# A recommender tower on eight cores: Gram matmuls in alternating halves, and one-time work put ahead of the first rows

### What does this kernel compute?

```python
e = stack([tbl_n[ids[:, n]] for n in range(26)], axis=1)   # 2048 x 26 x 64, gathered
x = layer_norm(dense @ Wd.T, gd, bd)                        # 2048 x 128
y = layer_norm(einsum('bnd,ed->bne', e, Ws), gs, bs)        # 26 x 128 for each row
y = layer_norm(einsum('bne,pn->bep', y, Wsi), gsi, bsi)     # 128 x 32
T = concatenate([x[:, None], swapaxes(y, 1, 2)], axis=1)    # 33 x 128
Z = einsum('bnd,bmd->bnm', T, T)                            # Gram matrix of each row
out = layer_norm(Z[:, TRIL_I, TRIL_J] @ Wl.T, gl, bl)[:, :384]   # 528 pairs -> 512, layer norm
h = relu(concatenate([out, dense], axis=1) @ W_top1 + b_top1)
h = relu(h @ W_top2 + b_top2)
y = h @ W_top3
```

### What does the change do?

Within `pair`, successive matmuls go to the lower and the upper 64 partitions of the output in turn, where before eight in a row went to the same 64; the reading patterns of `move` follow. The load of w1 no longer waits for the first gathers. The fold (`fold_weights`, `sum_wl`, `centre_fold`) comes ahead of the x matmuls and the first rows; `dense_hidden_const` and both `dense_hidden` come between the first and the second step, with their readers on ScalarE.

```diff
--- before.py
+++ after.py
@@
                 cut = wl_part(k)
                 sp.dma_start(wl[:, cut, :], wl_pairs[:, cut, :]).then_inc(wl_in[k], 16)
 
+            sp.dma_start(w1[:, :, :], w_top1).then_inc(w1_in, 16)
             sp.wait_ge(gathered[0], 16 * STREAMS * chunk(0)[2])
-            sp.dma_start(w1[:, :, :], w_top1).then_inc(w1_in, 16)
             sp.dma_start(picks[:, :, :], picks_in_blocks).then_inc(picks_in, 16)
             sp.wait_ge(gathered[2], 16 * STREAMS * chunk(2)[2])
             sp.dma_start(w2[:, :, :], w_top2).then_inc(w2_in, 16)
@@
                         pe.wait_ge(gram_read, 2 * s)
                     else:
                         pe.wait_ge(xsum_read, 1)
-                rows = slice(DUO * PR * h, DUO * PR * (h + 1))
                 for g in range(DG):
                     m = columns(s, h).start // DUO + g
-                    if g == DG - 1 and moves_ahead(s):
+                    at_g, half = divmod(DG * h + g, 2)
+                    rows = slice(DUO * PR * half, DUO * PR * (half + 1))
+                    if at_g == DG - 1 and half == 0 and moves_ahead(s):
                         pe.wait_ge(regrouped, 2 * moves_ahead(s))
-                    last = pe.matmul(gram_ps[rows, g, :] if g < DG - 1 else gram_last[rows, :], items[:, m, Z0:Z0 + DUO * PR],
-                                     items[:, m, 0:GRAM], start=True, stop=True)
+                    last = pe.matmul(gram_ps[rows, at_g, :] if at_g < DG - 1 else gram_last[rows, :],
+                                     items[:, m, Z0:Z0 + DUO * PR], items[:, m, 0:GRAM], start=True, stop=True)
                 last.then_inc(paired, 1)
 
             def move(k):
@@
                             k0 = X + DUO * JJ * block + r
                             pick = ident[:, rows] if block == 0 else picks[:, block - 1, STEP_B * (DUO * h + r):STEP_B * (DUO * h + r + 1)]
                             out = moved[PR * quarter:PR * (quarter + 1), 0:n, begin:begin + STEP_B * len(steps)].rearrange(
-                                "p j (t h g r) -> p h r t g j", h=STREAMS, g=DG, r=DUO)[:, h, r]
+                                "p j (t g h r) -> p h r t g j", h=2, g=DG, r=DUO)[:, h, r]
                             pe.matmul(out, pick, gram[:, slots, :, k0:k0 + DUO * (n - 1) + 1:DUO], start=block < Q,
                                       stop=block >= Q or block == 0, skip_group_check=True)
-                        out = moved_s[:, begin:begin + STEP_B * len(steps)].rearrange("p (t h g r) -> p h r t g", h=STREAMS, g=DG,
+                        out = moved_s[:, begin:begin + STEP_B * len(steps)].rearrange("p (t g h r) -> p h r t g", h=2, g=DG,
                                                                                      r=DUO)[:, h, r]
                         last = pe.matmul(out, ident[:, rows], gram[:, slots, :, ONE], start=True, stop=True)
                 last.then_inc(blocks_moved, 1)
@@
             pe.matmul(u_ps[:, 0:D], ws_c[:, :], ws_c[:, 0:D], start=True, stop=True).then_inc(form_done, 1)
             pe.wait_ge(wsi_ready, 1)
             pe.matmul(moved_ps[:, 0:PR], ones[0:N, :], wsi_c[0:N, 0, :], start=True, stop=True).then_inc(wbar_done, 1)
+            pe.wait_ge(fold_ready, 1)
+            fold_weights(range(JJ))
             pe.wait_ge(wd_ready, 1)
             x_ps = z_ps[0][:, :, :].rearrange("p b q -> p (b q)")[:, 0:B]
             for f in range(FC):
@@
             pe.matmul(z_ps[1][:, :, :].rearrange("p b q -> p (b q)")[:, 0:B], ones[:, :], x_sq[:, :], start=True,
                       stop=True).then_inc(x_summed, 1)
             apply_form(0)
-            pe.wait_ge(fold_ready, 1)
-            fold_weights(range(JJ))
+            pe.wait_ge(late_in, 16)
+            pe.wait_ge(w1_in, 16)
+            dense_hidden_const(range(H1C))
             pe.wait_ge(wsi_ready, 2)
             compress(0)
+            dense_hidden(0)
             pe.wait_ge(ws_g_ready, 1)
             pe.wait_ge(bias_row_in, 16 * STREAMS)
             pe.wait_ge(sums_ready, 1)
             pe.wait_ge(x_ready, 3)
             pe.matmul(xsum_ps, ones[:, 0:1], items[:, :, X:X + DUO], start=True, stop=True).then_inc(xsum_done, 1)
+            dense_hidden(1)
             pe.wait_ge(x_std, 1)
             for s in range(1, STEPS):
                 transpose(s)
@@
                 project(s - 1, 0)
                 project(s - 1, 1)
                 compress(s)
-                if s == 1:
-                    pe.wait_ge(late_in, 16)
-                    pe.wait_ge(w1_in, 16)
-                    dense_hidden_const(range(H1C))
-                if s in (2, 3):
-                    dense_hidden(s - 2)
                 if s == QUARTERS + 1:
                     pairs_ready(0)
                     pe.wait_ge(wl_ready, JJ)
@@
             act.wait_ge(consts_set, 1)
             act.wait_ge(pair_g_ready, 2)
             act.activation(table_sd[:, :], eps[:, :], ACT.Sqrt)
-            for jj in range(0, JJ // 2):
+            for jj in range(JJ):
                 sum_wl(jj)
+            centre_fold()
 
             act.wait_ge(x_done, 1)
             x_ps = z_ps[0][:, :, :].rearrange("p b q -> p (b q)")[:, 0:B]
@@
             act.activation(x_sd[:, :], z_ps[1][:, :, :].rearrange("p b q -> p (b q)")[:, 0:B], ACT.Sqrt, bias=eps[:, :],
                            scale=1.0 / E).then_inc(x_std, 1)
             std_emb(0)
-            for jj in range(JJ // 2, JJ):
-                sum_wl(jj)
-            centre_fold()
+            add_const()
             copy_u(0)
+            read_dense(0)
             copy_xsum()
+            read_dense(1)
             for s in range(1, STEPS):
                 copy_emb_t(s)
                 if s in (3, 5, 7):
@@
                 std_z(s - 1, 1)
                 copy_u(s)
                 if s == 1:
-                    add_const()
                     scale_w1(0)
                     scale_w1(1)
                     scale_w1(2)
-                if s in (2, 3):
-                    read_dense(s - 2)
                 if s == QUARTERS + 2:
                     read_pairs(0, 0)
                     read_pairs(0, 1)
@@
                 last = dve.tensor_copy(form[cut, cut], u_ps[cut, 0:D])
             last.then_inc(form_ready, 1)
 
-            dve.wait_ge(x_in, 32)
-            centre(wd[:, :, :], wd[:, :, :], means[:, 1 + PAIRS:1 + PAIRS + FC], E, 2).then_inc(wd_ready, 1)
-
             dve.wait_ge(late_in, 16)
             dve.tensor_tensor(fold[:, :, :], part("fold_b").rearrange("p (j m) -> p j m", m=SUMS),
                               part("fold_g").rearrange("p (j m) -> p j m", m=SUMS), ALU.mult).then_inc(fold_ready, 1)
+
+            dve.wait_ge(x_in, 32)
+            centre(wd[:, :, :], wd[:, :, :], means[:, 1 + PAIRS:1 + PAIRS + FC], E, 2).then_inc(wd_ready, 1)
+
             centre(ws_g[:, :], part("ws_t2"), means[:, 0:1], E, 4).then_inc(prep, 1)
             dve.wait_ge(prep, 7)
             for h in range(STREAMS):
```

### What did one profiled run look like?

One profiled execution on the slowest core, in us unless ns is written; L12 is line 12 of the kernel. 1 busy time (PEld: TensorE's weight loads), 2 busy tenths in 40 slices (PEclk: granted clock), 3 DMA queues, 4 the chain that ended last, 5 costly groups with the idle time before them and its releaser, 6 DMA issues.

```text
span 145.2 us, 2576 instructions; the slowest of 8 cores (138.4 to 145.2 us)
## 1 busy us (share of the span) xinstructions
PE 107.2 (74%) x1006; PEld 80.3 (55%) x1006; DVE 62.7 (43%) x138; ACT 53.2 (37%) x139; POOL 59.1 (41%) x65
## 2 busy tenths in 40 slices
PE   0023599829987866994673869839989699999974
PEld 0012382315973755684272629735976478988952
DVE  1759928605804803550860327007605862070250
ACT  0008124932683640563343044024633651303302
POOL 0579838568657545645726645730110000002000
PEclk9999999986999999999999599987999999999999
DMA  3894149111015101001001001000000000000000
GB/s 100 186 286 151 27 125 336 46 26 18 19 28 161 18 18 31 12 18 27 18 14 25 11 18 32 18 14 5 0 0 5 0 7 0 5 0 2 5 0 0
DMA packets 3555, 6.57 MB, mean 45 GB/s; under 512 B 1171, under 2 KB 1430, under 8 KB 3414
## 3 DMA queue, kind: packets, MB, share of 16 engines
q1 hardware_dynamic: 1446, 4.12, 9.1%
q0 software_dynamic: 1664, 1.71, 6.2%
q10 hardware_dynamic: 432, 0.58, 1.4%
HBM read 6.39 MB, written 0.00 MB: 44 GB/s over the span
## 4 chain that ended last, share of the span: by engine, by line
PE 29%; DMA 25%; POOL 20%; issue 10%; another core or an unknown queue 8%; ACT 3%; DVE 2%; DVEq 0%; ACTq 0%
DMA emb<-in_table,idx 23%; POOL emb L327 20%; PE z_ps L388 5%; PE gram_ps L404 4%; PE form_ps L441 3%; PE top_ps L464 2%; DMA ids_sb<-in_ids 2%; PE moved_ps L428 2%; PE z_ps L464 2%; PE form_ps L362 2%; PE u_ps L441 1%; PE end_ps L441 1%; ACT emb_t L605 1%; PE u_ps L375 1%
## 5 line engine op out<-in xcount | busy, mean ns | idle before, releaser
L327 POOL DMA_INDIRECT emb<-in_table,idx x52 | 52.3, 1005 | 39.4 <-DMA emb<-in_table,idx 25.5
L858 DVE TENSOR_TENSOR prod<-form_ps,emb 128x384 f32<-128x384 f32 (+1 forms) x8 | 4.7, 591 | 43.8 <-PE form_ps L362 43.8
L388 PE MATMUL z_ps<-u_sb,ws_z 128*128 128x512 f32 x32 | 17.5, 669 | 1.4 <-DVE items L901 1.2
L362 PE MATMUL form_ps<-form,emb_t 128*128 128x128 f32 x52 | 10.4, 353 | 7.4 <-ACT emb_t L605 6.8
L404 PE MATMUL gram_ps<-items 128*64 128x65 f32 x224 | 14.7, 225 | 0.7 <-DVE items L901 0.7
L339 POOL TENSOR_TENSOR sq_sum<-pair_sq 128x128 f32<-128x128 f32 x2 | 0.9, 452 | 34.8 <-ACT pair_sq L663 34.8
L404 PEld LDWEIGHTS gram_ps<-items 128*64 128x64 f32 x224 | 13.4, 137 | 2.7 <-DVE items L901 1.2
L375 PEld LDWEIGHTS u_ps<-wsi_w,emb_s 128*128 128x128 f32 x64 | 9.5, 190 | 9.1 <-DVE emb_s L884 5.6
L362 PEld LDWEIGHTS form_ps<-form,emb_t 128*128 128x128 f32 x52 | 8.5, 246 | 9.6 <-ACT emb_t L605 8.8
L375 PE MATMUL u_ps<-wsi_w,emb_s 128*128 128x192 f32 (+4 forms) x64 | 10.8, 311 | 3.1 <-DVE emb_s L884 2.0
L891 DVE TENSOR_REDUCE z_sum<-z_sq 128x16 f32<-128x512 f32 x16 | 10.6, 682 | 2.0 <-ACT z_sq L628 1.6
(11 more groups left out here) (139 smaller groups left out, 184.9 us busy)
## 6 DMA issues: line engine op xcount, KB each, us to landing
wl<-in_wl_pairs SPq DMA_DIRECT2D x5, 256.0 KB
w<-in_w_top SPq DMA_DIRECT2D x1, 1280.0 KB
emb<-in_table,idx POOLq DMA_INDIRECT x52, 3.7
w<-in_w_top SPq DMA_DIRECT2D x1, 512.0 KB
front_sb<-in_front SPq DMA_DIRECT2D x1, 508.0 KB
picks<-in_picks SPq DMA_DIRECT2D x1, 384.0 KB, 7.9
dense<-in_dense_t ACTq DMA_DIRECT2D x1, 256.0 KB
late_sb<-in_late ACTq DMA_DIRECT2D x1, 179.0 KB
```

The source lines that it names most:

```text
L327: pool.indirect_dma_start(emb[:, t, j, h, :], None, table, bass.IndirectOffsetOnAxis(ap=idx[:, k:k + 1], axis=0)).then_inc(gathered[s], 16)
L362: last = pe.matmul(form_ps[:, a, :, :].rearrange("p h d -> p (h d)"), emb_t[s % 2][:, a, :], form[:, :], start=True, stop=True)
L388: pe.matmul(z, ws_z[:, h, :], u_sb[s % 2][h][:, :, :].rearrange("p b q -> p (b q)"), start=True, stop=True).then_inc(z_done, 1)
```

### How long did it take before?

| | before |
|---|---|
| time, median of 3 runs | 147.58 us |
| profiled execution, time | 147.04 us |
| span of the slowest core (3) | 145.2 us |
| spans of cores 0 to 3 | 144.0, 142.8, 141.6, 145.2 us |
| spans of cores 4 to 7 | 139.5, 139.4, 139.6, 138.4 us |
| granted TensorE clock, all cores | 0.951 to 0.965 |
| TensorE busy | 107.2 us (74%) |
| GpSimd, VectorE, ScalarE busy | 59.1, 62.7, 53.2 us |
| Gram matmuls (L404 into gram_ps), busy | 14.7 us in all |
| chain that ended last | PE 29%, DMA 25%, POOL 20%, issue 10% |

### What was expected?

Gathers were taken to bound the kernel up to 78 us, then TensorE. The sum 147.6 - 3.4 (Grams) - 1.2 (early w1) = 143.0 became 143.4 us, as gathers beside w1 may land later; 8 in 10 between 141.3 and 146.3 us.

### Faster or slower?

New time over old: 0.966, so faster.

The changed kernel takes 142.20 us (median of 4 runs, 141.87 to 142.42); the kernel before has 147.94 us over its now 4 runs. The medians differ by 5.7 us. The ratio is 0.966, 95% interval 0.962 to 0.970, which is about 5.0 us less. The profiled execution took 141.87 us, its slowest core 140.0 us from first to last instruction.

A forecast was written before the change was run, and what follows sets the result against it.

The forecast's parts named there:

- Gathers set the pace up to 78 us, TensorE behind them, and the Grams of the last four steps lie on the path.: On the slowest core TensorE waits for gathers up to 78 us, then sets the end, with hardly a gap after 96 us.
- Alternating halves overlap as the quarters of the move do.: Gram matmuls, 0.88 ns a column one after another, would run about two at a time like the move's, 0.42 ns.
- A step costs 0.95 us, so 3.4 us in all.: A step's Gram matmuls fall from 1.83 to about 0.95 us; over the last four steps, 4 x 0.85 = 3.4 us.
- The load of w1 makes two waits for gathers long; I take back 1.2 of 2.5 us.: Two early waits, 3.98 and 3.38 us against 2.44 us; w1 issued some ten us earlier moves the gathers up 1.2 us.
- The moved fold and layer one count nothing, as steps 2 to 4 wait for gathers.: Steps 0 and 1 come about 3 us later; steps 2 to 4 lose that work but wait for gathers: nothing counted.
- The strongest way to a slower end.: Halves do not overlap, and w1 delays first gathers and rows by 4 us for good: 151 us; slower by over 1%, 0.04.

### Why was the prediction right, and where it was off?

**The outcome.** Forecast were 143.4 us with a range of 141.3 to 146.3 us, measured are 142.2 us. There are two shown causes. The main one, by the medians, is that Gram matmuls now run two at a time: this edit alone took 147.31 us to 144.56 us, 2.75 us less (ratio 0.983, 0.974 to 0.992). The second is that the load of w1 no longer falls on the gathers: this edit alone took 147.31 us to 145.66 us, 1.65 us less (0.984, 0.973 to 0.996). The two ratios are too close to rank the causes for certain. Both together gave 143.62 us, 3.7 us less. The forecast had 4.2 us less in all, measured are 5.0 us by the ratio; where the last part of it comes from is open.

**"Gathers set the pace up to 78 us, TensorE behind them, and the Grams of the last four steps lie on the path."** Right for the part behind the gathers. From step 7 to the end, which holds the Gram matmuls of two steps, the traces show 36.7 us before and 35.1 or 35.0 us after: 1.6 to 1.7 us less, and 0.75 + 0.92 = 1.7 us by the starts of the Gram passes. Ahead of that the gathers held TensorE up less than the prediction took them to: on the slowest core before, TensorE waited for them at steps 4 and 5 alone, for 1.18 and 1.92 us. After the change it waits for none on the three slowest cores, so there the gathers no longer set the pace.

**"Alternating halves overlap as the quarters of the move do."** Right, and this is shown down to the single pass. Successive starts of Gram passes in the tail, in ns, from the two traces:

```
before: 108 58 61 56 58 58 59 58 58 59 61 55 ...
after:    6 102 6 52  6 54  5 52  6 52  8 51 ...
```

Before, each pass starts some 58 ns behind the last; after, two start 6 ns apart and the next two 53 ns later. The trace of the kernel before already has such pairs at the one place in a step where the half changes: about the middle, starts follow each other by 6, 53, 55, 3, 55 and 3 ns. The Trainium skill's page "TensorEngine Tiling (Array Packing)", section "Key Properties", says that different tiles can load weights and multiply in parallel. By that rule, the trace agrees: two passes in 59 ns.

**"A step costs 0.95 us, so 3.4 us in all."** The mechanism was right, the term a little too large. The steady rate is what was forecast: 32 passes at 29 to 30 ns would be 0.95 us. But the first gap of about 100 ns, and 152 ns from the last Gram pass to the start of what follows, are the same before and after and don't halve. From the first to the last start, 32 passes took 1.68 us before and take 0.93 us after, 0.75 us less; in the last step, where the two halves of the rows come apart, 16 passes took 0.93 us and take 0.46 us, 0.92 us less for both. That is 3 x 0.75 + 0.92 = 3.2 us of TensorE's time, and 2.75 us were measured at the end.

**"The load of w1 makes two waits for gathers long; I take back 1.2 of 2.5 us."** The load was shown to make the waits long; the size was near. The waits were 3.98 and 3.38 us on the slowest core and are 2.4 to 2.8 us wherever w1 is loaded early. The gathers lost nothing beside the early load: the one with index 12 (the 13th) is issued at 25.4 to 27.9 us before and at 23.8 to 24.9 us after, on all cores. Step 5 starts 1.3 us earlier in the median of the four cores of the long die (in each profile one die of four cores is 4 to 8 us longer than the other and sets the time) and 3.3 us on the short die. At the end, 1.65 us are left with the load of w1 moved alone, and 3.7 - 2.75 = 0.9 us beside the alternating Grams, on the median. The forecast of 1.2 us stands between the two, but it was a share taken of 2.5 us without a reason for its size, so that it fits is in part luck: on the long die the gain shrinks on the way. With the load moved alone, that die issues index 12 2.0 us earlier and index 38 0.5 us earlier.

**"The moved fold and layer one count nothing, as steps 2 to 4 wait for gathers."** Open. For the fold no effect is seen: 0.974 of before with it moved and 0.974 without, either known to about 1%. Step 0 and step 1 did start about 2 us later, where 3 us were forecast (step 1 at 33.6 us on core 3, where it was at 31.2 us), and this was gone by step 2, as forecast: 43.1 against 42.7 us. But the reason given does not hold as it stands, as on the slowest core before only step 4 of these waits for a gather, by 1.18 us. The whole change is at 0.966 and 0.968 in two sets of runs, and at 0.974 with layer one put back behind steps 1 to 3. So placing layer one ahead of the second step may be worth about 1 us, with intervals that overlap; this stays open. The traces give a hint of how, which no run tests: with layer one put back the granted clock is lower, 0.902 against 0.933 on the long die in the median of all runs. On core 7 TensorE is then busy for 4.6 of the 8 us from 24 to 32 us, and the granted clock of the next 4 us is 0.50; with the whole change it is busy for 6.8 us of them, and the clock behind is 0.91.

**"The strongest way to a slower end."** It did not come: the halves overlap, and the early w1 held nothing up for long. The fold took 6.51 us and not 4.48 us when it came this early, but no gather waits for it. Its first passes start 0.85 us apart, twice the 0.43 us of the others. That is the pace of the projections, also of 512 columns, in a stretch whose granted clock is 0.51; the granted clock shown for the fold's own stretch is 1.00, so the cause is open.

### What carries over to other kernels?

Where matmuls that fill half of the output partitions follow each other into the same half, changing half at each one costs no instruction and took them to 0.6 of their time here. Look in the same trace for a group that already changes part, and take its rate a column as the forecast. Price the gaps at the two ends of a group apart, as they didn't shrink. A big load that was issued beside a paced chain of small gathers cost the chain slow landings at the two pauses it covered; moved ahead of the first pause, it cost nothing that these runs show. Before counting on earlier gathers, see how long TensorE really waits for them on the slowest core, here 3.1 us in all: past that, they bring nothing.

### What did the runs show of the hardware?

**One die is held up, and it isn't always the same one.** In all eight profiled executions one die of four cores is 4 to 8 us longer. Of the kernel before it was die 0 in all seven runs on one chip and die 1 in all eleven on the other, in one run of each both dies. The long die shows waits of ScalarE that no record of its own core ends, printed as `<-remote`. The timeline of the kernel after, core 7 (engine, line, operation, idle time before and what ended it):

```profile
87.68 1.04 PE L405 MATMUL gram_ps<-items 128*64 128x65 f32 x28
...
88.55 0.29 PE L405 MATMUL moved_ps<-items 128*64 128x65 f32 x4
88.77 0.55 PE L355 MATMUL form_ps<-front_sb,emb 128*128 128x128 f32 x3
...
91.62 0.55 ACT L640 ACTIVATE gram<-gram_ps 128x455 f32<-128x455 f32 x1 [5.46 <-remote]
...
92.72 0.58 PE L362 MATMUL form_ps<-form,emb_t 128*128 128x128 f32 x1 [3.41 <-ACT emb_t L605]
```

By the records the Gram matmuls are done at 88.84 us, and the copy that waits for them starts at 91.62 us, 2.8 us later. The kernel before has the same at the same step, on its slowest core:

```profile
93.45 0.55 PE L355 MATMUL form_ps<-front_sb,emb 128*128 128x128 f32 x3
...
95.60 0.55 ACT L640 ACTIVATE gram<-gram_ps 128x455 f32<-128x455 f32 x1 [5.95 <-remote]
```

On core 3 of the kernel after, on the short die, the copy starts at 86.50 us, 0.05 us behind the end of the Gram matmuls. Between 60 and 100 us no core of a short die has such a wait in any of the eight profiles, and 28 of the 32 cores of the long dies have one or two. What holds the copy up is in no record. The long die's traces also lack records: its cores have 1,173 to 1,441 updates of semaphores each in the eight traces, where those of the short die have 1,697 to 1,708 for as many instructions. So `<-remote` may stand for a record that is missing, and the recording itself may be what delays this die; no run here tells these apart.

**The clock falls behind this wait.** Busy time by stretch of the kernel before, core 3, and then of the kernel after, core 7 (stretch, its length, busy us of PE, PEld, DVE, ACT, POOL, granted clock, DMA share, GB/s):

```profile
92.00:96.00 4.00, 2.00 (x33) 1.69 (x30) 0.00 (x0) 0.40 (x1) 2.01 (x3) 1.00 0.14 25
96.00:100.00 4.00, 3.30 (x9) 2.27 (x10) 1.28 (x3) 0.90 (x4) 0.94 (x1) 0.59 0.04 8
```

```profile
88.00:92.00 4.00, 1.32 (x33) 1.01 (x27) 0.00 (x0) 0.38 (x1) 1.96 (x3) 1.00 0.13 25
92.00:96.00 4.00, 3.27 (x9) 2.24 (x10) 1.28 (x3) 0.87 (x4) 0.94 (x1) 0.51 0.05 8
96.00:100.00 4.00, 4.00 (x17) 2.92 (x16) 2.86 (x7) 2.27 (x6) 0.00 (x0) 0.64 0.00 0
```

TensorE waits for the late copy, and then the granted clock of the next stretch is 0.59 or 0.51: the lower of its two levels, 1.2 GHz, for most of it. The four projection passes behind it take 3.41 us on core 7 and 1.9 us at full clock. The Trainium skill's page "TensorE: Matmul & The Clock Gate", section "What's actually happening", says that the default state is throttled and activity releases it; the two traces agree, as either drop follows a wait in which TensorE did nothing.

**With the Gram matmuls shorter, the granted clock was lower.** With the Gram alternation alone the short die's clock is 0.925 to 0.950, where the kernel before has 0.951 to 0.963. TensorE's wait for the gathers of step 4 on these cores is 3.3 to 5.0 us and was 0.5 to 3.9 us: the work between two gathers got shorter and the gathers came no earlier. That the longer wait is what lowered the clock is a reading, not tested apart. The tail itself, from step 7 on, shows a granted clock of 1.00 on the slowest cores before and after.
